# A next-round tile's variance joined to a unit's power, and the shift placed after the sum, in a 30-step scan

## What was changed

The variance of a next-round tile is written into one more column of the buffer of unit n+4's variances, and that unit's power takes this column along (fifth of four, third of two). GpSimd's own power for the tile falls away, and x_norm, two slots after, reads the unit's result and waits for the unit's power. On VectorE the shift of unit n+3 moves from ahead of the slot's stats and sum to behind them, ahead of the variance, in every slot of the scan loop.

```
-        ve = [sb(f"ve{q}", [128, QT]) for q in range(QUADS)]
-        rs = [sb(f"rs{q}", [128, QT]) for q in range(QUADS)]
+        ve = [sb(f"ve{q}", [128, QT + 1]) for q in range(QUADS)]
+        rs = [sb(f"rs{q}", [128, QT + 1]) for q in range(QUADS)]
...
-            def x_rstd(i):
-                rstd(x_rs[0:R], x_ve[0:R], 1, "x_variance", i + 1, "x_rstd")
...
-            def f_rstd(n, q):
+            def f_rstd(n, q, x=None):
...
-                rstd(rs[q][0:R, 0:tiles], ve[q][0:R, 0:tiles], tiles, "variance", n + 1, "rstd")
+                if x is not None:
+                    pool.wait_ge(S("x_variance"), x + 1)
+                wide = tiles + (x is not None)
+                rstd(rs[q][0:R, 0:wide], ve[q][0:R, 0:wide], wide, "variance", n + 1, "rstd")
...
-                    for e in range(2):
-                        if xx and s == X_AT[e] + 4:
-                            x_rstd(t * 2 + e)
...
-                        f_rstd(n + 3, (s + 3) % QUADS)
+                        f_rstd(n + 3, (s + 3) % QUADS, t * 2 + X_AT.index(s - 4) if xx and s - 4 in X_AT else None)
...
-            def x_var(i):
+            def x_var(i, n, q):
                 dve.wait_ge(S("x_mean"), i + 1)
-                v.tensor_scalar(x_ve[0:R], x_mv[0:R, 1:2], EPS, None, ALU.add).then_inc(S("x_variance"), 1)
-
-            def x_norm(i, at):
-                dve.wait_ge(S("x_rstd"), i + 1)
+                at = unit_tiles(n)
+                v.tensor_scalar(ve[q][0:R, at:at + 1], x_mv[0:R, 1:2], EPS, None, ALU.add).then_inc(S("x_variance"), 1)
+
+            def x_norm(i, at, n, q):
+                dve.wait_ge(S("rstd"), n + 1)
...
-                    if not (last and s + 3 >= SLOTS):
-                        f_shift(n + 3, (s + 3) % QUADS)
                     if not (last and s + 4 >= SLOTS):
                         f_stats(n + 4, (s + 4) % QUADS)
                     if end and s + QUADS >= SLOTS:
...
                     else:
                         f_sum(n + QUADS, q, product(b, unit_tiles(n)))
+                    if not (last and s + 3 >= SLOTS):
+                        f_shift(n + 3, (s + 3) % QUADS)
                     if not (last and s + 4 >= SLOTS):
                         f_var(n + 4, (s + 4) % QUADS)
```

More of the change, by code:

```diff
@@ L321, in build @@
         x_mv = sb("x_mv", [128, 2])
-        x_ve = sb("x_ve", [128, 1])
-        x_rs = sb("x_rs", [128, 1])
         first = ExitStack()
@@ L637, in f_rstd @@
                     pool.wait_ge(S("stats"), n + 1)
-                    pool.tensor_scalar(ve[q][0:R], st[q][0:R, :, 2], 1.0 / D, EPS, ALU.mult, ALU.add).then_inc(S("variance"), 1)
-                rstd(rs[q][0:R, 0:tiles], ve[q][0:R, 0:tiles], tiles, "variance", n + 1, "rstd")
+                    pool.tensor_scalar(ve[q][0:R, 0:QT], st[q][0:R, :, 2], 1.0 / D, EPS, ALU.mult, ALU.add).then_inc(S("variance"), 1)
+                if x is not None:
+                    pool.wait_ge(S("x_variance"), x + 1)
+                wide = tiles + (x is not None)
+                rstd(rs[q][0:R, 0:wide], ve[q][0:R, 0:wide], wide, "variance", n + 1, "rstd")
             def f_norm(n, q, tiles):
@@ L1174, in x_mean @@
                 v.bn_aggr(x_mv[0:R], x_st[0:R]).then_inc(S("x_mean"), 1)
-            def x_var(i):
+            def x_var(i, n, q):
                 dve.wait_ge(S("x_mean"), i + 1)
-                v.tensor_scalar(x_ve[0:R], x_mv[0:R, 1:2], EPS, None, ALU.add).then_inc(S("x_variance"), 1)
-            def x_norm(i, at):
-                dve.wait_ge(S("x_rstd"), i + 1)
-                v.tensor_scalar(h_next[0:R, bass.ds(at, 1), :].rearrange("p t f -> p (t f)"), x_1[0:R], x_mv[0:R, 0:1], x_rs[0:R, 0:1],
+                at = unit_tiles(n)
+                v.tensor_scalar(ve[q][0:R, at:at + 1], x_mv[0:R, 1:2], EPS, None, ALU.add).then_inc(S("x_variance"), 1)
+            def x_norm(i, at, n, q):
+                dve.wait_ge(S("rstd"), n + 1)
+                by = unit_tiles(n)
+                v.tensor_scalar(h_next[0:R, bass.ds(at, 1), :].rearrange("p t f -> p (t f)"), x_1[0:R], x_mv[0:R, 0:1], rs[q][0:R, by:by + 1],
                                 ALU.subtract, ALU.mult).then_inc(S("x_normed"), 1)
@@ L1325, in f_trip @@
                                 x_mean(t * 2 + e)
-                                x_var(t * 2 + e)
+                                x_var(t * 2 + e, n + 4, (s + 4) % QUADS)
                             if s == X_AT[e] + 5:
-                                x_norm(t * 2 + e, u * 2 + e)
-                    if not (last and s + 3 >= SLOTS):
-                        f_shift(n + 3, (s + 3) % QUADS)
+                                x_norm(t * 2 + e, u * 2 + e, n + 2, (s + 2) % QUADS)
                     if not (last and s + 4 >= SLOTS):
```

## The computation

```
def step(h, _):
    h = h + 0.01 * jnp.tanh(h)
    h = h * jax.nn.sigmoid(h)
    h = _layernorm(h, ln_w, ln_b)
    h = jnp.einsum('bsc,dc->bsd', h, W) + b
    return (h, None)
...
xn = _layernorm(x, axis=-1)
x = x + gnn(xn, edge_index, edge_weight) + mix(xn[None])[0]
x = x + ffn(_layernorm(x, axis=-1)[None])[0]      # 30 times step
```

## The kernel as it stood

| what | value |
| --- | --- |
| median of the runs | 4168.22 us |
| profiled execution | 4166.86 us, span 4165.0 us |
| busy share PE, DVE, ACT, POOL | 89%, 84%, 81%, 74% |
| PE, ACT, POOL busy in 3600 to 4100 us | 491.00, 488.06, 295.80 us |
| shift, L1198 (755 times) | mean 161 ns, idle before it 121.9 us, of it 116.9 for the power L579 |
| power of a unit, L579 | mean 1059 ns |
| power of a next-round tile, L579, 2000 to 2136 us | 4 times, mean 587 ns |
| both one-hot instructions, L1086 and L1089, 2000 to 2136 us | mean 946 and 1079 ns |
| norm L769, idle before it for the shift | 17.0 us, 41 times |

### Profiler output for the unedited kernel

How to read it: one execution, slowest core, us unless ns; L and a number is a source line. 1 busy time by engine, 2 the same in 40 slices (tenths; PEclk the granted TensorE clock), 3 DMA queues, 4 the chain that set the end, 5 groups by cost and what they waited for, 6 DMA issues and landing times.

```text
span 4165.0 us, 82503 instructions
## 1 busy us (share of the span) xinstructions
PE 3693.5 (89%) x30416; PEld 3258.6 (78%) x30416; DVE 3497.7 (84%) x6074; ACT 3354.7 (81%) x4895; POOL 3098.2 (74%) x3591
## 2 busy tenths in 40 slices
PE   0677777989998999999999999999999999999999
PEld 0455556878877888888888888888888888899999
DVE  6566657888888888888888888888888888999998
ACT  3222227888888899889989898988989989999998
POOL 4666658888888888888888888888888886555555
PEclk9798898999999999999999999999999999999999
DMA  8444322222222322222232222223222222100000
GB/s 293 141 136 124 113 80 83 80 80 79 81 78 80 105 76 82 83 76 82 80 105 78 82 84 76 80 84 99 81 83 79 80 81 59 53 1 1 1 1 26
DMA packets 215581, 340.29 MB, mean 82 GB/s; under 512 B 79352, under 2 KB 152694, under 8 KB 215186
## 3 DMA queue, kind: packets, MB, share of 16 engines
q0 software_dynamic: 80960, 219.99, 18.3%
q1 hardware_dynamic: 120126, 83.28, 6.8%
q10 hardware_dynamic: 14100, 31.75, 2.2%
HBM read 298.20 MB, written 36.65 MB: 80 GB/s over the span
## 4 chain that ended last, share of the span: by engine, by line
PE 38%; DVE 22%; ACT 17%; POOL 13%; issue 8%; another core or an unknown queue 1%; DMA 1%; ACTq 0%; DVEq 0%; POOLq 0%; SPq 0%
PE MM L1475 16%; PE TR L1467 11%; POOL gat_even L611 7%; DVE st L1188 6%; ACT T L769 6%; ACT v_high L778 5%; DVE v_low L1230 5%; PE AGG L1381 4%; ACT T L764 4%; POOL rs L579 4%; DVE T L1213 3%; PE MM L1427 2%; PE XB L1395 2%; POOL T L646 2%
## 5 line engine op out<-in xcount | busy, mean ns | idle before, releaser
L611 POOL DMA_INDIRECT gat_even<-xn_d,src_cur x1496 | 1503.7, 1005 | 432.0 <-issue 382.7
L1475 PE MATMUL MM<-w_high,v_high 128*128 128x256 f32 x5880 | 1730.1, 294 | 0.0
L1475 PE MATMUL MM<-w_low,v_high 128*128 128x256 f32 x5880 | 1666.1, 283 | 0.0
L1475 PE MATMUL MM<-w_high,v_low 128*128 128x256 f32 x5880 | 1664.5, 283 | 0.0
L1188 DVE BATCH_NORM_STATS2 st<-T 128x6 f32<-128x512 f32 x1470 | 970.7, 701 | 209.9 <-ACT T L764 199.8
L1475 PEld LDWEIGHTS MM<-w_low,v_high 128*128 128x128 f32 x5880 | 1130.7, 192 | 0.0
L1475 PEld LDWEIGHTS MM<-w_high,v_high 128*128 128x128 f32 x5880 | 1130.3, 192 | 0.0
L1475 PEld LDWEIGHTS MM<-w_high,v_low 128*128 128x128 f32 x5880 | 1128.3, 192 | 0.0
L769 ACT ACTIVATE T<-T,sh,rs 128x256 f32<-128x256 f32 x2072 | 1095.2, 594 | 17.0 <-DVE sh L1198 17.0
L1467 PE MATMUL TR<-ident,T 128*128 128x128 f32 x5916 | 815.5, 281 | 220.1 <-DVE v_low L1230 151.5
L778 ACT ACTIVATE v_high<-TR 128x1024 fp32r<-128x1024 f32 (+1 forms) x750 | 755.7, 1008 | 284.6 <-PE TR L1467 268.7
(11 more groups left out here) (201 smaller groups left out, 2500.2 us busy)
## 6 DMA issues: line engine op xcount, KB each, us to landing
gat_even<-xn_d,src_cur POOLq DMA_INDIRECT x1496
a_x<-in_x SPq DMA_DIRECT2D x24, 512.0 KB, 9.2
xn_d<-a_x ACTq DMA_DIRECT2D x24, 512.0 KB, 3.6
out_rows<-x_cur SPq DMA_DIRECT2D x23, 512.0 KB
a_x<-xn_d ACTq DMA_DIRECT2D x20, 512.0 KB
x_n<-xn_d SPq DMA_DIRECT2D x80, 128.0 KB
x_d<-x SPq DMA_DIRECT2D x80, 128.0 KB
x_cur<-x_d SPq DMA_DIRECT2D x20, 512.0 KB
```

Source lines behind the costliest of these rows:

```text
L611: pool.indirect_dma_start(gat[gathered_in(j)][c][:], None, xn_d, bass.IndirectOffsetOnAxis(ap=src_cur[j % 2][:, c:c + 1], axis=0)).then_in ...
L1475: last = mm(MM[b][0:R, t // 2, t % 2 * D:(t % 2 + 1) * D], rows_, w, start=k == 0, stop=k == len(products) - 1)
```

## A guess before measuring

Before, no single engine was taken to set the pace, all four being nearly full; after, a loop between ScalarE and VectorE within one step. 4168 + 100 + 145 = 4413 us, predicted as 4410, between 4310 and 4480.

## Measured

The kernel now needs 7.5% more time.

The changed kernel takes 4484.93 us (median of 8 runs, 4471.57 to 4490.12), the one before 4172.14 us in the runs beside it: a ratio of 1.075, with a 95% interval of 1.0735 to 1.0765. It is 313 us slower. The profiled execution has a span of 4469.3 us, 304.3 us more than the 4165.0 before.

A forecast was written before the change was run, and what follows sets the result against it.

The forecast's parts named there:

- The loop: Norm, silu, stats, sum, shift, next norm closing within one step: 4.59 us in the last stretch, 5.09 in the middle.
- The last round: Last stretch of the scan: 4.59 us a step against 3.90, +100 us over about 145 steps.
- The middle rounds: Middle stretch: 5.09 us against 4.98, one-hot steps longer; +3.5 to +4 us per trip, about +145 us over 38 trips.
- The spared waits: VectorE's 117 us of waits for a power and GpSimd's 47 us of powers, spared without shortening the loop.
- The strongest way to the other side: Middle stretch: GpSimd waits pace VectorE, 117 and 47 us return, ScalarE's slack hides the shift: about 4060 us; faster: 0.04.

## Looking back

### Why the forecast had the direction and the mechanism right and the range missed

The measured outcome is 4484.93 us against 4172.14, 7.5% slower. The main cause is the shift's new place behind the slot's stats and sum: with the shift put back ahead of them and the variance still riding in the unit's power, the kernel took 4167.31 us; with the shift moved alone and the next-round tile's own power kept, it took 4476.24 us.

**The loop: right.** The forecast read from the order of work that norm, silu, stats, sum, shift and the next norm would close within one slot between ScalarE and VectorE, where before the shift stood ahead of the stats and the way round took two slots. It gave the loop 4.59 us in the last round and 5.09 in the rounds before it. Measured: 4.63 and 5.12, in nearly every plain slot, which is one in which VectorE builds no one-hot matrix. ScalarE's idle time ahead of the norm rose from 17.0 to 578.4 us, VectorE's ahead of the stats from 209.9 to 701.5. Three runs bear the loop out at three of its edges. With the shift behind the stats but ahead of the sum, the way round is 1.12 us shorter, below the old pace, and the kernel took 4149.31 us. With one of ScalarE's two norm tiles of the last round given to GpSimd, the last round's slot fell from 4.63 to 4.13 us, the 0.5 us of that tile. With silu taken ahead of the norm, the norm's waits for the shift fell to 1.1 us and VectorE's for silu to 0.5; this edge is the least well shown, since the kernel still took 4428.71 us. In the last round a second loop, through the transposes, held it (4.37 us); what held it in rounds 2 to 4 stays open.

The Trainium skill, "Trainium Architecture — The Big Picture", section "Inside one NeuronCore", says that each engine works through a stream of its own and meets the others only at semaphores. The trace is in line with this: of a turn of 4.62 us, 0.04 lie between an end on one engine and the start that waited for it on the other (0.02 twice in the chain of waits). The rest is four groups of work and a small shift in series.

**The last round: right, slightly low.** Forecast +100 us over about 145 slots, measured +109 over 149 (583.1 to 691.8).

**The middle rounds: the term that failed.** Forecast +145 us, from +3.5 to +4 us in each of 38 trips of 15 slots; measured +194 over the first four rounds (34, 51, 53 and 56), or 4.9 in each of 40 trips. The time of a trip after the change was right, 78 to 79 us forecast and 78.6 measured (mean of 24 trips inside rounds 2 to 4). The pace before was not: the forecast took 74.77 us for a trip from one stretch of 15 slots, where the same 24 trips took 73.5 us on average, each between 71.8 and 75.6. That made the difference per trip 1.3 us too small, about 50 us in sum. The time lies 5 us beyond the upper bound of 4480; with 73.5 us in its place, sum and bound would have stood about 50 us higher. The stretch ran into the end of a round, where VectorE also adds the round's result, but that does not account for the slow pace. A stretch that starts at the same slot of a trip, in the middle of the next round, with no such addition, took 74.86 us (ScalarE's timeline of the kernel before, first and last norm of either):

```profile
2014.93 1.58 ACT L769 ACTIVATE T<-T,sh,rs 128x256 f32<-128x256 f32 x3
2089.70 1.58 ACT L769 ACTIVATE T<-T,sh,rs 128x256 f32<-128x256 f32 x3
...
2312.27 1.58 ACT L769 ACTIVATE T<-T,sh,rs 128x256 f32<-128x256 f32 x3
2387.13 1.58 ACT L769 ACTIVATE T<-T,sh,rs 128x256 f32<-128x256 f32 x3
```

The pace before varies from trip to trip, and the window happened on a slow one; a range that rested on it had to be wider above. Of the 72 us between the sum of 4413 and the 4484.93 measured, 49 lie in this term and 9 in the last round. Another 4 are the median of the kernel before (4168 then, 4172 in the runs beside the change), and 9 the distance of the medians, 313 us, over that of the two profiled executions, 304.

**The spared waits: right that they do not help here.** VectorE's waits for a power ahead of the shift fell from 116.9 to 5.4 us and GpSimd's 47 us of small powers fell away, and neither shortened anything while the loop held. GpSimd stood idle 761.4 us ahead of its part of the norm, 189.5 before. The run with the shift behind the stats and ahead of the sum was 0.5% faster than the kernel before; its waits for a power were 6.5 us, and that they made the gain is not shown. The riding variance alone gave 0.9991 (0.9978 to 1.0004), which can't be told from nothing.

**The strongest way to the other side** was that the waits for GpSimd really pace VectorE and that the late shift hides in ScalarE's slack. It failed: VectorE's waits for GpSimd all but vanished, and the time grew. In the last round ScalarE had no slack to hide a delay in: it was busy 488.06 of 500 us before, and 416.49 of 500 after. The price of about 4060 us that the forecast put on this case doesn't follow from its own terms either: 4168 less 117 less 47 is 4004.

### What to carry to other kernels

Before moving an instruction within a software-pipelined slot, walk round every cycle of waits that the new order closes, divide its length by the number of slots it spans, and compare that with the present slot. A step that only looks later may turn a cycle over two slots into one over one; here the last 1.12 us of delay cost 7.5%, and with the first 1.24 alone the kernel was 0.5% faster than before. Take the present pace from many turns, and not from one window.

### What the runs showed of the hardware that was not expected

- Once the loop held, the pace was steady: slots of 4.62 to 4.64 us through the last round, where before they alternated between 3.76 and 4.05. Here a gap of the same size in every slot was the sign of such a loop. The Trainium skill, "Perfetto Trace Analysis", section "Optimization Strategy", says that the same gap repeating can mean too few buffers for the next tile. Here the gap of 0.77 us ahead of each norm came from the order of the work: with the same buffers and the shift one place earlier it was gone in the last round.
- The Trainium skill, "Perfetto Trace Analysis", section "Identifying the Most-Contended Engine", looks first at the engine that is occupied most. Here that share says little: the time grew by 304 us while no engine's busy time grew by more than 1.1% (TensorE 3693.5 to 3730.6 us), and what set the pace were two engines of 78% and 76%.
- GpSimd's power has a large part that doesn't depend on the columns: on 128 partitions it took 0.59 us for one column, 0.79 for two, 1.04 for four and 1.20 for five (the first in the kernel before, the others in the kernel after). By these figures about 0.44 us are paid per instruction and 0.15 per column, an estimate; the means vary with the run, for two columns from 0.77 to 0.92.
